# Node statistics of a graph layer: five joined operations per batch of two chunks in place of one aggregate per tile

## The chip, the cores and the metric

The kernel runs on one core of one Trainium2 chip. The metric is the device time of one execution in microseconds (us), and the time of a kernel is the median of its runs. A profiled execution gives a span from its first to its last recorded instruction, and every time below that is not called a median is counted from the start of that span. The engines are named PE (TensorE), DVE (VectorE), ACT (ScalarE), POOL (GpSimd) and SP (SyncE).

## The reference, cut to what matters

Rows are normalised, a graph layer adds messages of 10,000 edges to 20,000 nodes, and a layer of eight experts follows. The change concerns the first normalisation alone, that of the node rows:

```python
def _layernorm(x, axis=-1, eps=1e-05):
    m = jnp.mean(x, axis=axis, keepdims=True)
    v = jnp.var(x, axis=axis, keepdims=True)
    return (x - m) / jnp.sqrt(v + eps)
...
edge_index = jnp.stack([src, dst])
x = x + _L0_gnn_ref(_layernorm(x, axis=-1), edge_attr_3, edge_attr_8, ...)   # x is 20000 x 256
x = x + _L0_ffn_ref(_layernorm(x, axis=-1)[None], ...)[0]
```

`_L0_gnn_ref` returns its first argument plus the aggregated messages, so each node row becomes x + layernorm(x) + update. With a mean m and r = 1/sqrt(v + eps) of each row, that is x times (1 + r) minus m r, to which the update is added later.

## The kernel before

The program has three blocks, one after the other, and all engines meet between them: the edge and node block (0 to 364 us), the routing block and the expert block. The change lies in the first block.

The 20,480 padded node rows are 160 tiles of 128 rows and 256 columns. Eight tiles are a chunk (`CT`), so there are 20 chunks; SP loads each as two halves of four tiles into a ring of six buffers `xin`. Chunks form 11 batches: chunks 0 and 1 are a batch each, and then two chunks are a batch (2 and 3, 4 and 5, to 18 and 19). The 10,000 edges are 20 groups of 512, and group g goes through one step of all engines.

For each chunk, `node_statistics` on DVE takes `bn_stats` of its eight tiles (L684). That operation writes six numbers per row, three for the even and three for the odd columns: a count, a mean (places 1 and 4) and the count times the variance (places 2 and 5). After a wait for the last of them, eight `bn_aggr` (L689) join the halves into a mean and a variance per row in `node_mv`. For each batch the inverse root follows: POOL computes it for batches 0 to 6 (`node_scales`, L475 and L476), DVE itself for batches 7 to 10 (`own_node_rstd`, L696 to L706, eleven small operations on 128x16 in which each waits for the one before). `node_coefs` (L715, L716) makes the scale and the bias, and ACT applies them to the rows of the batch (`add_own_rows`, L562) and stores the rows. SP loads a chunk into a buffer once the chunk that was there has been stored.

The order of work is written out by hand, and each engine works through its own list in order. In step g (0 to 7) DVE does `receivers(g)` (L750 to L759), then `messages(g)` (L777 to L798), in whose middle stand the statistics of chunk 2g + 4, then `node_coefs` of the batch with chunk 2g + 2, then the statistics of chunk 2g + 5 and those of edge rows (`edge_statistics`, L736 and L741, which use an aggregate operation as well). Steps 8 to 19 have no node statistics. PE runs, per step, `radial_second` (L633, the weights of the next group into `ps_w`), `radial_first` (L626), `aggregate` (L644) and `transform` (L652). ACT copies the result of `aggregate` (L572, L573) before `transform` can start, and the result of `transform` (L577, L578) after it. POOL gathers edge rows (L451) and scatters updates into the output (L125).

The chain object marks an operation (`mark`: it raises a semaphore of DVE when done) and waits until all marked ones, or all but the last few, are done (`wait(back)`); `link` is a mark and a wait.

Of the kernel before, what the change touches and what calls it, by code (L numbers as in the profile page):

```python
# [21 lines left out]
ALU = mybir.AluOpType  # L22
# [5 lines left out]
I32 = mybir.dt.int32  # L28
U32 = mybir.dt.uint32

P = 128
D = 256
MUL = 64
NN, NE = 20000, 10000
GT = 4
# [4 lines left out]
EG = -(-NE // GR)  # L40
# [27 lines left out]
EPS = 1e-5  # L68
# [127 lines left out]
def edge_and_node_block(nc, io, x1, shared, writes, constants, early):  # L196
# [11 lines left out]
    with ExitStack() as ctx:  # L208
# [15 lines left out]
        edge_sq = sb("edge_sq", [P, EG * GT, 3])  # L224
        edge_len = sb("edge_len", [P, EG * GT])
        root = sb("root", [P, EG * GT])
        root_bits = sb("root_bits", [P, EG * GT], I32)
        root_t = sb("root_t", [P, EG * GT])
        root_u = sb("root_u", [P, EG * GT])
        minus_half = sb("minus_half", [P, 2 * CT])  # L230
        edge_dir = sb("edge_dir", [P, EG * GT, 3])
# [4 lines left out]

        xin = [shared[:, h * CT * D:(h + 1) * CT * D].rearrange("p (t d) -> p t d", d=D) for h in range(2)]
        xin += [sb(f"xin{h}", [P, CT, D]) for h in range(2, RING)]
        node_stats = [sb(f"node_stats{h}", [P, CT, 6]) for h in range(2)]
        node_mv = [sb(f"node_mv{h}", [P, 2 * CT, 2]) for h in range(2)]  # L240
        node_var = sb("node_var", [P, 2 * CT])
        own_var = sb("own_var", [P, 2 * CT])
        own_bits = sb("own_bits", [P, 2 * CT], I32)
        own_root = sb("own_root", [P, 2 * CT])
        own_t = sb("own_t", [P, 2 * CT])
        own_u = sb("own_u", [P, 2 * CT])
        dst_groups = sb("dst_groups", [EG, GR], I32)
        last_row = sb("last_row", [EG, 1], I32)
        last_chunk = sb("last_chunk", [EG, 1], I32)
# [193 lines left out]
        def _(pool):  # L443
# [23 lines left out]

            def node_scales(n):
                m = CT * len(BATCHES[n])
                pool.wait_ge(node_mv_ready, BATCHES[n][-1] + 1)  # L470
                if n:
                    pool.wait_ge(node_rstd_ready, n)
                if n >= 2:
                    pool.wait_ge(node_coef_ready, n - 1)
                chain.link(nc.gpsimd.tensor_scalar(node_var[:, :m], node_mv[n % 2][:, :m, 1], EPS, None, ALU.add))  # L475
                nc.gpsimd.tensor_tensor(node_rstd[n % 2][:, :m], node_var[:, :m], minus_half[:, :m],  # L476
                                        ALU.pow).then_inc(node_rstd_ready, 1)

# [193 lines left out]
        def _(v):  # L672
# [3 lines left out]
            def node_statistics(c):  # L676
                n = BATCH[c]
                first = CT * (c - BATCHES[n][0])
                if c >= 2:
                    v.wait_ge(node_mv_ready, c - 1)  # L680
                for a in range(2):
                    v.wait_ge(x_in[c % RING][a], 16 * (c // RING + 1))
                    for t in range(GT):
                        ins = nc.vector.bn_stats(node_stats[c % 2][:, a * GT + t], xin[c % RING][:, a * GT + t])  # L684
                chain.link(ins)
                if n >= 2:
                    v.wait_ge(node_coef_ready, n - 1)
                for t in range(CT):
                    ins = nc.vector.bn_aggr(node_mv[n % 2][:, first + t], node_stats[c % 2][:, t])  # L689
                ins.then_inc(node_mv_ready, 1)  # L690

            def own_node_rstd(n):
                m = CT * len(BATCHES[n])
                stt = nc.vector.scalar_tensor_tensor
                v.wait_ge(node_mv_ready, BATCHES[n][-1] + 1)
                chain.link(ts(own_var[:, :m], node_mv[n % 2][:, :m, 1], EPS, None, ALU.add))  # L696
                chain.link(ts(own_bits[:, :m], own_var[:, :m].bitcast(I32), 1, None, ALU.logical_shift_right))
                chain.link(ts(own_root[:, :m].bitcast(I32), own_bits[:, :m], -1.0, float(MAGIC), ALU.mult, ALU.add))
                for i in range(3):
                    chain.link(stt(out=own_t[:, :m], in0=own_root[:, :m], scalar=-0.5, in1=own_var[:, :m], op0=ALU.mult,  # L700
                                   op1=ALU.mult))
                    chain.link(tt(own_u[:, :m], own_t[:, :m], own_root[:, :m], ALU.mult))
                    if i < 2:
                        chain.link(stt(out=own_root[:, :m], in0=own_u[:, :m], scalar=1.5, in1=own_root[:, :m],
                                       op0=ALU.add, op1=ALU.mult))
                nc.vector.scalar_tensor_tensor(out=node_rstd[n % 2][:, :m], in0=own_u[:, :m], scalar=1.5,  # L706
                                               in1=own_root[:, :m], op0=ALU.add,
                                               op1=ALU.mult).then_inc(node_rstd_ready, 1)

            def node_coefs(n):  # L710
                m = CT * len(BATCHES[n])
                if n >= BY_POOL:
                    own_node_rstd(n)
                v.wait_ge(node_rstd_ready, n + 1)
                ts(node_scale[n % 4][:, :m], node_rstd[n % 2][:, :m], 1.0, None, ALU.add)  # L715
                nc.vector.scalar_tensor_tensor(out=node_bias[n % 4][:, :m], in0=node_mv[n % 2][:, :m, 0], scalar=-1.0,  # L716
                                               in1=node_rstd[n % 2][:, :m], op0=ALU.mult,
                                               op1=ALU.mult).then_inc(node_coef_ready, 1)

# [121 lines left out]

            def directions():
                stt = nc.vector.scalar_tensor_tensor
                chain.link(ts(root_bits[:], edge_len[:].bitcast(I32), 1, None, ALU.logical_shift_right))
                chain.link(ts(root[:].bitcast(I32), root_bits[:], -1.0, float(MAGIC), ALU.mult, ALU.add))
                for _ in range(4):
                    chain.link(stt(out=root_t[:], in0=root[:], scalar=-0.5, in1=edge_len[:], op0=ALU.mult, op1=ALU.mult))
                    chain.link(tt(root_u[:], root_t[:], root[:], ALU.mult))
# [1074 lines left out]
```

## Time and profile before

| what | us |
|---|---|
| median of 3 runs | 1419.08 (1413.65 to 1420.54) |
| the profiled execution, its own time | 1418.93 |
| its span | 1417.1 |
| DVE busy over the span | 1005.7 (71%) |
| PE busy over the span | 1220.0 (86%) |
| edge and node block | 0 to 364 |
| from there to the end of the span | 1053 |

The busy shares are averages over blocks that have different limits, so the stretches of the first block are read apart. "Idle before" stands behind a row in brackets in the views in order of time, with what ended it. The clock column is the share of full speed that TensorE was granted, where 1.00 is 2.4 GHz and 0.50 is 1.2 GHz.

### The profile page before, as it was taken

The page shows a single profiled execution, that of the slowest core. Times are in us where ns is not written, and L with a number is a line of the kernel's source. Part 1 is how long each engine was busy: PE and PEld are TensorE (multiplying, and loading weights), DVE is VectorE, ACT ScalarE, POOL GpSimd, SP SyncE. Part 2 cuts the span into 40 slices and gives each one's busy share as a digit, 9 for nine tenths or more (in the row PEclk, how much of TensorE's full clock was granted, in tenths as well). Part 3 has the DMA queues.
Part 4 walks back from the last instruction along what each step waited for, and adds up shares of the span by engine and source line. Part 5 has one row for each costly group of instructions (what it writes and reads, how often), then busy time and mean ns, then how long its engine had stood idle before and what let it go on. Part 6 is the DMA issues. An engine that isn't in the chain of part 4 may idle for free.

```text
span 1417.1 us, 26819 instructions
## 1 busy us (share of the span) xinstructions
PE 1220.0 (86%) x7869; PEld 1068.4 (75%) x7870; DVE 1005.7 (71%) x2164; ACT 954.8 (67%) x2127; POOL 1006.8 (71%) x913
## 2 busy tenths in 40 slices
PE   2487678888899146999999999999999999999995
PEld 0244344555565036999999999999999999999995
DVE  7999997998799894756657555755755575556754
ACT  3789897886566364767667666766666776666673
POOL 6888778876588205767778767777776787678874
PEclk9977766999999587999999999999999999999998
DMA  9789996555667003533434333433423352233333
GB/s 326 224 277 284 275 219 168 74 77 111 183 211 266 2 10 95 111 45 47 110 45 84 75 46 46 109 49 49 111 46 44 46 116 46 45 48 52 53 54 40
DMA packets 131810, 153.02 MB, mean 108 GB/s; under 512 B 17218, under 2 KB 118658, under 8 KB 131606
## 3 DMA queue, kind: packets, MB, share of 16 engines
q0 software_dynamic: 51328, 64.07, 28.8%
q1 hardware_dynamic: 58758, 66.60, 14.6%
q10 hardware_dynamic: 21648, 21.49, 4.5%
q8 instruction: 29, 0.48, 0.2%
q14 instruction: 47, 0.39, 0.1%
HBM read 98.30 MB, written 53.81 MB: 107 GB/s over the span
## 4 chain that ended last, share of the span: by engine, by line
PE 56%; issue 2%; ACT 2%; POOL 1%; DMA 1%; DVE 0%; ACTq 0%; POOLq 0%
PE f_ps_y L1713 28%; PE f_ps_h L1701 26%; PE f_ps_x L1691 2%; ACT y_all L1651 1%; DMA sg<-stat_rows,idx_now 1%; ACT h_hi L1640 0%; ACT h_all L1641 0%; POOL xg L1446 0%; POOL sg L1452 0%; ACT f_xn L1625 0%; POOL out L1585 0%; DVE clean_end L1828 0%; DVE clean_end L1827 0%; ACT f_xn L1602 0%; DVE y_sum L1808 0%
## 5 line engine op out<-in xcount | busy, mean ns | idle before, releaser
L1640 ACT ACTIVATE h_hi<-f_ps_h,c_b 128x384 fp32r<-128x384 f32 (+1 forms) x416 | 236.4, 568 | 267.3 <-PE f_ps_h L1701 267.3
L1751 DVE TENSOR_TENSOR h_lo<-h_all,h_hi 128x768 fp32r<-128x768 f32 (+1 forms) x208 | 184.2, 885 | 255.8 <-ACT h_all L1641 255.1
L1713 PE MATMUL f_ps_y<-w_hi,h_hi 128*128 128x256 f32 x1136 | 325.4, 286 | 0.0
L1713 PE MATMUL f_ps_y<-w_hi,h_lo 128*128 128x256 f32 x1136 | 320.5, 282 | 0.0
L1713 PE MATMUL f_ps_y<-w_lo,h_hi 128*128 128x256 f32 x1136 | 319.2, 281 | 0.0
L1563 POOL DMA_INDIRECT out<-clean,put_now x156 | 257.1, 1648 | 56.7 <-issue 47.0
L1701 PE MATMUL f_ps_h<-x_hi,w_hi 128*128 128x384 f32 (+1 forms) x832 | 270.9, 326 | 9.4 <-issue 3.4
L1446 POOL DMA_INDIRECT xg<-out,idx_now x156 | 186.8, 1197 | 127.2 <-issue 119.6
L1701 PE MATMUL f_ps_h<-x_lo,w_hi 128*128 128x384 f32 (+1 forms) x832 | 268.0, 322 | 0.0
L1701 PE MATMUL f_ps_h<-x_hi,w_lo 128*128 128x384 f32 (+1 forms) x832 | 268.0, 322 | 0.0
L1641 ACT ACTIVATE h_all<-f_ps_h,c_b 128x384 f32<-128x384 f32 (+1 forms) x416 | 237.6, 571 | 0.0
L1452 POOL DMA_INDIRECT sg<-stat_rows,idx_now x156 | 189.6, 1216 | 47.9 <-issue 47.9
L1713 PEld LDWEIGHTS f_ps_y<-w_lo,h_hi 128*128 128x128 f32 x1136 | 215.4, 190 | 0.0
L1713 PEld LDWEIGHTS f_ps_y<-w_hi,h_hi 128*128 128x128 f32 x1136 | 213.3, 188 | 0.5 <-DVE h_lo L1751 0.3
L1713 PEld LDWEIGHTS f_ps_y<-w_hi,h_lo 128*128 128x128 f32 x1136 | 213.3, 188 | 0.0
L1701 PEld LDWEIGHTS f_ps_h<-x_hi,w_hi 128*128 128x128 f32 x832 | 157.2, 189 | 13.9 <-issue 8.4
L1701 PEld LDWEIGHTS f_ps_h<-x_lo,w_hi 128*128 128x128 f32 x832 | 157.5, 189 | 0.0
L1701 PEld LDWEIGHTS f_ps_h<-x_hi,w_lo 128*128 128x128 f32 x832 | 157.2, 189 | 0.0
L633 PE MATMUL ps_w<-fc,hidden 64*128 64x320 f32 x160 | 68.6, 587 | 57.9 <-DVE tmp_h L792 57.1
L644 PEld LDWEIGHTS ps_agg<-same,msg 128*128 128x128 f32 x320 | 67.4, 227 | 66.7 <-issue 57.1
L644 PE MATMUL ps_agg<-same,msg 128*128 128x512 f32 (+3 forms) x320 | 113.1, 514 | 1.6 <-ACT late_rows L578 1.6
L125 POOL DMA_INDIRECT out<-rows,upd_row x48 | 85.0, 1772 | 28.4 <-DMA out<-rows,upd_row 14.8
(241 smaller groups left out, 2270.3 us busy)
## 6 DMA issues: line engine op xcount, KB each, us to landing
shared<-out SPq DMA_DIRECT2D x40, 512.0 KB, 4.2
w_raw<-in_w SPq DMA_DIRECT2D x16, 1024.0 KB, 5.2
xin<-in_x SPq DMA_DIRECT2D x24, 512.0 KB, 7.9
out<-xin ACTq DMA_DIRECT2D x24, 512.0 KB, 5.4
shared<-in_x SPq DMA_DIRECT2D x16, 512.0 KB, 5.3
out<-shared ACTq DMA_DIRECT2D x16, 512.0 KB, 5.0
dst_row<-in_dst SPq DMA_DIRECT2D x20, 256.0 KB, 4.9
xg<-out,idx_now POOLq DMA_INDIRECT x156
```

What stands on the lines that cost most here:

```text
L125: nc.gpsimd.indirect_dma_start(out, bass.IndirectOffsetOnAxis(self.upd_row[:, GT * g + t:GT * g + t + 1].bitcast(U32), 0), rows[:, t, :], ...
L633: ins = nc.tensor.matmul(ps_w[:, t, :5 * MUL], hidden[:, t * P:(t + 1) * P], fc2[:], start=True, stop=True)
L644: ins = nc.tensor.matmul(ps_agg[:, c, t * P:], msg[g % 2][:, t].rearrange("p u j -> p (u j)")[:, c::2], same[g % 2][t][:], start=t == 0, s ...
L1446: return nc.gpsimd.indirect_dma_start(self.xg[:, i, :], None, self.out, bass.IndirectOffsetOnAxis(idx[:, i, 0:1].bitcast(U32), 0), bounds_ ...
L1452: return nc.gpsimd.indirect_dma_start(self.sg[:, i, :], None, self.stat_rows, bass.IndirectOffsetOnAxis(idx[:, i, 1:2].bitcast(U32), 0), b ...
L1563: nc.gpsimd.indirect_dma_start(out, bass.IndirectOffsetOnAxis(put_now[:, i:i + 1].bitcast(U32), 0), clean[:, i, :], None, bounds_check=ROW ...
L1640: nc.scalar.activation(h_hi[:, f, :n * P], ps_h[:, f % SLOTS, :n * P], ACT.Relu, bias=b1[:, e, f:f + 1])
L1641: nc.scalar.activation(h_all[f // 2 % 2][:, f % 2, :n * P], ps_h[:, f % SLOTS, :n * P], ACT.Relu, bias=b1[:, e, f:f + 1]).then_inc(h_taken, 1)
L1691: ins = nc.tensor.transpose(ps_x[:, c, i * P:(i + 1) * P], xn[:, i, c * P:(c + 1) * P], ident[:])
L1701: ins = nc.tensor.matmul(ps_h[:, f % SLOTS, :tiles * P], weights[s][:, w], x[:, c, :tiles * P], start=n == 0, stop=n == 5)
L1713: ins = nc.tensor.matmul(ps_y[:, i], x[:, f, i * P:(i + 1) * P], weights[s][:, w], start=i != 1 and f == 0 and n == 0, stop=f == KF - 1 an ...
L1751: tt(h_lo[:, pair, :n * P], h_all[j % 2][:, :, :n * P], h_hi[:, pair, :n * P].bitcast(F32), ALU.subtract).then_inc(h_lo_ready, 1)
```

## The change

The aggregate operations of the node statistics go away, 160 in all. In their place `joined_halves` runs once per batch, on the six numbers of all 16 tiles at a time (8 in batches 0 and 1), and works out from the half means a and b and the half sums of squares: the gap a - b, the sum of the squares, the gap squared, the sum a + b, and from these four times the variance. The factors 1/4 and -1/2 that this leaves over are put into operations that were there already: the additions of EPS in `node_scales` and `own_node_rstd` become a multiplication and an addition, and the -1 in the bias becomes -0.5. The scratch tiles are existing ones under other names. The wait for `bn_stats` stands behind the last chunk of a batch alone, and the semaphore `node_mv_ready` counts batches where it counted chunks. `root_bits` shares the memory of `root_t`, in code that runs once at the start.

```diff
-        node_stats = [sb(f"node_stats{h}", [P, CT, 6]) for h in range(2)]
-        node_mv = [sb(f"node_mv{h}", [P, 2 * CT, 2]) for h in range(2)]
+        node_stats = [sb(f"node_stats{h}", [P, 2 * CT, 6]) for h in range(2)]
+        node_sum = [sb(f"node_sum{h}", [P, 2 * CT]) for h in range(2)]
+        node_spread = [sb(f"node_spread{h}", [P, 2 * CT]) for h in range(2)]
...
+        half_gap, half_squares, square = own_t, own_u, own_root
...
             def node_scales(n):
                 m = CT * len(BATCHES[n])
-                pool.wait_ge(node_mv_ready, BATCHES[n][-1] + 1)
+                pool.wait_ge(node_mv_ready, n + 1)
...
-                chain.link(nc.gpsimd.tensor_scalar(node_var[:, :m], node_mv[n % 2][:, :m, 1], EPS, None, ALU.add))
+                chain.link(nc.gpsimd.tensor_scalar(node_var[:, :m], node_spread[n % 2][:, :m], 0.25, EPS,
+                                                   ALU.mult, ALU.add))
...
             def node_statistics(c):
                 n = BATCH[c]
                 first = CT * (c - BATCHES[n][0])
-                if c >= 2:
-                    v.wait_ge(node_mv_ready, c - 1)
+                if n >= 2:
+                    v.wait_ge(node_mv_ready, n - 1)
                 for a in range(2):
                     v.wait_ge(x_in[c % RING][a], 16 * (c // RING + 1))
                     for t in range(GT):
-                        ins = nc.vector.bn_stats(node_stats[c % 2][:, a * GT + t], xin[c % RING][:, a * GT + t])
-                chain.link(ins)
+                        ins = nc.vector.bn_stats(node_stats[n % 2][:, first + a * GT + t],
+                                                 xin[c % RING][:, a * GT + t])
+                if c == BATCHES[n][-1]:
+                    chain.link(ins)
+                    joined_halves(n)
+
+            def joined_halves(n):
+                m = CT * len(BATCHES[n])
+                halves = node_stats[n % 2]
                 if n >= 2:
                     v.wait_ge(node_coef_ready, n - 1)
-                for t in range(CT):
-                    ins = nc.vector.bn_aggr(node_mv[n % 2][:, first + t], node_stats[c % 2][:, t])
-                ins.then_inc(node_mv_ready, 1)
+                chain.mark(tt(half_gap[:, :m], halves[:, :m, 1], halves[:, :m, 4], ALU.subtract))
+                chain.mark(tt(half_squares[:, :m], halves[:, :m, 2], halves[:, :m, 5], ALU.add))
+                chain.wait(1)
+                chain.mark(tt(square[:, :m], half_gap[:, :m], half_gap[:, :m], ALU.mult))
+                tt(node_sum[n % 2][:, :m], halves[:, :m, 1], halves[:, :m, 4], ALU.add)
+                chain.wait()
+                nc.vector.scalar_tensor_tensor(out=node_spread[n % 2][:, :m], in0=half_squares[:, :m],
+                                               scalar=4 / D, in1=square[:, :m], op0=ALU.mult,
+                                               op1=ALU.add).then_inc(node_mv_ready, 1)
...
-                nc.vector.scalar_tensor_tensor(out=node_bias[n % 4][:, :m], in0=node_mv[n % 2][:, :m, 0], scalar=-1.0,
+                nc.vector.scalar_tensor_tensor(out=node_bias[n % 4][:, :m], in0=node_sum[n % 2][:, :m], scalar=-0.5,
```

DVE's list before, in step 0, from the middle of the messages to the edge statistics (names as in the code, a number behind a name is the buffer's):

```order
L785 TENSOR_TENSOR tmp_a<-y0 128x256 x3
L684 BN_STATS node_stats0<-xin4 128x6 x8
L689 BN_AGGR node_mv1<-node_stats0 128x2 x8
L790 TENSOR_TENSOR tmp_d<-tmp_f,ps_w 128x256
L792 TENSOR_TENSOR tmp_h<-tmp_a,ps_w 128x768
L793 TENSOR_TENSOR tmp_g<-tmp_b,tmp_c 128x768
L795 TENSOR_TENSOR msg0<-tmp_e,tmp_d 128x256
L798 TENSOR_TENSOR msg0<-tmp_g,tmp_h 128x256x3
L715 TENSOR_SCALAR node_scale2<-node_rstd0 128x16
L716 SCALAR_TENSOR_TENSOR node_bias2<-node_mv0,node_rstd0 128x16
L684 BN_STATS node_stats1<-xin5 128x6 x8
L689 BN_AGGR node_mv1<-node_stats1 128x2 x8
```

The same place of DVE's list with the change; L698 to L704 are the five new operations, and L731 and L732 are L715 and L716 of before:

```order
L801 TENSOR_TENSOR tmp_a<-y0 128x256 x3
L687 BN_STATS node_stats1<-xin4 128x6 x8
L806 TENSOR_TENSOR tmp_d<-tmp_f,ps_w 128x256
...
L732 SCALAR_TENSOR_TENSOR node_bias2<-node_sum0,node_rstd0 128x16
L687 BN_STATS node_stats1<-xin5 128x6 x8
L698 TENSOR_TENSOR own_t<-node_stats1 128x16
L699 TENSOR_TENSOR own_u<-node_stats1 128x16
L701 TENSOR_TENSOR own_root<-own_t 128x16
L702 TENSOR_TENSOR node_sum1<-node_stats1 128x16
L704 SCALAR_TENSOR_TENSOR node_spread1<-own_u,own_root 128x16
```

The statistics of chunk 4 are followed by the messages at once, and behind those of chunk 5 five operations stand where eight stood; the lists of ACT, PE, POOL and SP keep their order.

## Rows read from the trace of the kernel before

**Rows 1.** Busy time of each engine by stretch, x instructions; clock, DMA share, GB/s.

```profile
core 0: us, PE busy (x) PEld busy (x) DVE busy (x) ACT busy (x) POOL busy (x), PEclk, DMA share, GB/s
39.00:200.00 161.00, 110.58 (x308) 60.96 (x309) 158.11 (x596) 136.11 (x285) 125.22 (x106) 0.78 0.91 255
226.00:250.00 24.00, 20.26 (x60) 12.89 (x61) 14.50 (x48) 15.15 (x35) 19.89 (x16) 0.64 0.56 119
250.00:364.00 114.00, 96.17 (x407) 62.07 (x405) 97.61 (x244) 84.41 (x178) 78.19 (x48) 0.99 0.52 81
364.00:462.00 98.00, 95.47 (x638) 58.74 (x639) 93.93 (x194) 66.81 (x117) 83.47 (x200) 1.00 0.77 238
```

**Rows 2.** DVE's waits, 0 to 345 us: for whom, total us, times, longest us.

```profile
DVE tmp_d L777 <- PE ps_w L633: 16.0, 6, 7.5
DVE edge_stats L736 <- DMA rows<-in_x,src: 2.8, 1, 2.8
```

**Rows 3.** DVE in order of time, step 2, chunk 8: start us, us, what, xcount.

```profile
86.28 2.70 DVE L684 BATCH_NORM_STATS2 node_stats<-xin 128x6 f32<-128x256 f32 x8
89.02 0.64 DVE L689 BATCH_NORM_AGGREGATE node_mv<-node_stats 128x2 f32<-128x6 f32 x8
89.58 0.39 DVE L790 TENSOR_TENSOR tmp_d<-tmp_f,ps_w 128x256 f32<-128x256 f32 x1
```

**Rows 4.** DVE in order of time, step 7: own inverse root, coefficients, chunk 19.

```profile
194.01 0.17 DVE L700 SCALAR_TENSOR_TENSOR own_t<-own_root,own_var 128x16 f32<-128x16 f32 x1
194.22 0.17 DVE L702 TENSOR_TENSOR own_u<-own_t,own_root 128x16 f32<-128x16 f32 x1
...
195.34 0.17 DVE L715 TENSOR_SCALAR node_scale<-node_rstd 128x16 f32<-128x16 f32 x1
195.42 0.17 DVE L716 SCALAR_TENSOR_TENSOR node_bias<-node_mv,node_rstd 128x16 f32<-128x16 f32 x1
195.50 2.70 DVE L684 BATCH_NORM_STATS2 node_stats<-shared 128x6 f32<-128x256 f32 x8
```

**Rows 5.** Lines 684, 689, 702: count, ns min/median/max, first and last start us, shape.

```profile
L684 DVE BATCH_NORM_STATS2 node_stats<-shared x64: 397/408/423, 12.0 to 197.8; 128x6 f32<-128x256 f32 x64
...
L689 DVE BATCH_NORM_AGGREGATE node_mv<-node_stats x160: 147/149/183, 14.7 to 198.7; 128x2 f32<-128x6 f32 x160
...
L702 DVE TENSOR_TENSOR own_u<-own_t,own_root x12: 174/175/249, 151.9 to 204.8; 128x16 f32<-128x16 f32 x12
```

**Rows 6.** ACT's L562: its waits, 60 to 230 us (total, times); then chunk 16.

```profile
  DVE node_bias L716: 7.7, 5
...
195.62 2.57 ACT L562 ACTIVATE xin<-xin,node_bias,node_scale 128x256 f32<-128x256 f32 x5 [1.99 <-DVE node_bias L716]
```

**Rows 7.** PE's transforms and DVE's messages in order of time, from 228 us.

```profile
228.57 3.78 PE L652 MATMUL ps_agg<-lin,agg 128*128 128x128 f32 x16 [4.84 <-ACT agg L573]
237.02 0.49 DVE L777 TENSOR_TENSOR tmp_d<-y 128x256 f32<-128x256 f32 x1 [7.49 <-PE ps_w L633]
247.41 2.05 PE L652 MATMUL ps_agg<-lin,agg 128*128 128x128 f32 x16 [1.16 <-ACT agg L573]
...
258.94 2.05 PE L652 MATMUL ps_agg<-lin,agg 128*128 128x128 f32 x16 [1.60 <-ACT agg L573]
```

**Rows 8.** PE busy (x), granted clock, DMA share, GB/s in stretches of 5 us.

```profile
230.00:235.00 5.00, 5.00 (x17) 0.50 0.84 169
...
245.00:250.00 5.00, 3.84 (x24) 1.00 0.53 91
```

**Rows 9.** SP's loads of chunk 19, two halves: issue times, then time to landing.

```profile
L366 SPq DMA_DIRECT2D shared<-in_x x2: 373/373/373, 172.8 to 179.2; - x2
...
DMA to landing us min/median/max: 4.5/6.4/8.2
```

**Rows 10.** POOL in order of time: scatter of group 15, then the next block's start.

```profile
321.71 1.54 POOL L125 DMA_INDIRECT out<-xin,upd_row  x1 [3.94 <-issue]
...
364.21 0.10 POOL L1099 MEMSET power<- 128x8 f32 x1 [10.63 <-POOLq L208]
```

More of the change, by code:

```diff
@@ L226, in edge_and_node_block @@
         root = sb("root", [P, EG * GT])
-        root_bits = sb("root_bits", [P, EG * GT], I32)
         root_t = sb("root_t", [P, EG * GT])
+        root_bits = root_t[:].bitcast(I32)
         root_u = sb("root_u", [P, EG * GT])
@@ L694, in own_node_rstd @@
                 stt = nc.vector.scalar_tensor_tensor
-                v.wait_ge(node_mv_ready, BATCHES[n][-1] + 1)
-                chain.link(ts(own_var[:, :m], node_mv[n % 2][:, :m, 1], EPS, None, ALU.add))
+                v.wait_ge(node_mv_ready, n + 1)
+                chain.link(ts(own_var[:, :m], node_spread[n % 2][:, :m], 0.25, EPS, ALU.mult, ALU.add))
                 chain.link(ts(own_bits[:, :m], own_var[:, :m].bitcast(I32), 1, None, ALU.logical_shift_right))
@@ L843, in directions @@
                 stt = nc.vector.scalar_tensor_tensor
-                chain.link(ts(root_bits[:], edge_len[:].bitcast(I32), 1, None, ALU.logical_shift_right))
-                chain.link(ts(root[:].bitcast(I32), root_bits[:], -1.0, float(MAGIC), ALU.mult, ALU.add))
+                chain.link(ts(root_bits, edge_len[:].bitcast(I32), 1, None, ALU.logical_shift_right))
+                chain.link(ts(root[:].bitcast(I32), root_bits, -1.0, float(MAGIC), ALU.mult, ALU.add))
                 for _ in range(4):
```

## Prediction

> **What bounds the kernel now.** I read the busy times by stretch first, because the change lies in the first block and an average over the span hides it. From 39 to 200 us DVE is busy 158.11 of 161.00 us, ACT 136.11, POOL 125.22 [rows 1]. The view of waits confirms that DVE is the bound there: the largest item, 16.0 us for `ps_w`, comes after 226 us [rows 2, 7], and no wait of that view falls between 40 and 226 us. So each microsecond that leaves DVE's list in steps 0 to 7 moves the later steps forward.
>
> From 226 to 250 us DVE is busy 14.50 of 24.00 us [rows 1]. PE and ACT hand work to each other there: `transform` waits for ACT's copy, the next `ps_w` follows the transform, and DVE waits 7.49 us for that [rows 7]. From 250 us on such a round takes 11.53 us (from 247.41 to 258.94) [rows 7]. This loop was set going by ACT's row work, which on chunk 16 waited for DVE's coefficients until 195.62 us [rows 6]. An earlier coefficient moves the loop, and with it the end of the block. Behind it POOL stands idle 10.63 us before the routing block starts [rows 10], and in that block DVE is busy 93.93 of 98.00 us [rows 1]. Nothing there starts at a set time, so I let a shift of the block's end pass through to the end of the kernel.
>
> **The change part by part.** The eight aggregates of a chunk cost less than their durations say. One lasts 149 ns [rows 5], but eight lie within 0.64 us, and the next instruction starts 0.56 us after the first of them [rows 3]. Operations that don't wait for each other overlap, and follow 0.07 us apart ((0.64 - 0.149) / 7). The wait ahead of them costs something too: eight `bn_stats` take 2.70 us and the last of them 0.41 us [rows 3, 5], so they follow (2.70 - 0.41) / 7 = 0.327 us apart, and a ninth instruction that need not wait could start at 86.28 + 8 x 0.327 = 88.90 us. The aggregates start at 89.02 us, 0.12 us later. A chunk thus pays 0.12 + 0.56 = 0.68 us, and a batch of two 1.36 us.
>
> With the change the first chunk of a batch pays nothing. The second pays the 0.12 us and then the five operations. Nearest to these are DVE's own operations on 128x16: two that depend on each other start 0.21 us apart (194.01, 194.22), two that don't start 0.08 us apart (195.34, 195.42) [rows 4]. The gap starts at 0 and the squares at 0.08; the gap squared waits for the gap, 0.21; the sum follows at 0.29; the last waits for that one, 0.50; the next instruction can start at 0.58. Together 0.70 us a batch, so a batch of two gains 0.66 us, and a batch of one nothing to speak of (0.70 against 0.68).
>
> The new operations read every sixth number, which no small operation of the trace does. L716 reads every second number of `node_mv` and takes the same 0.17 us as its neighbours [rows 4], so I take 0.17. The bounds: at the spacing of the aggregates, 0.07 us, without a wait, the five would take 0.35 us, and a batch would gain 0.89 us. At the longest operation of this shape, 249 ns [rows 5], each ending before the next starts, they take about 1.25 us and a batch gains nothing (1.36 - 0.12 - 1.25). Over eight steps that is 0 to 7.1 us.
>
> Which batches count: the first three lie before step 0. Chunks 0 and 1 gain nothing, and the gain on chunks 2 and 3 goes into the 2.8 us that DVE then waits for gathered rows [rows 2], which POOL issues and which don't come earlier. Steps 0 to 7 hold the eight batches that count. Up to the coefficients at 195.42 us seven of them are done, and the first chunk of the eighth: 7 x 0.66 + 0.68 = 5.3 us. The second chunk of that one (chunk 19) pays 0.02 us more than before.
>
> Edits costed at nothing: the multiplication that joins the addition of EPS is in the same instruction, on POOL and on DVE. `root_bits` changes no instruction's count. One wait moves: POOL's node scales now wait for a batch, but already waited for its last chunk, so nothing is queued longer behind it. On DVE nothing is queued behind the new waits except the edge statistics, and their 0.50 us is in the sum.
>
> What is late next: the loads must keep up. Chunk 19's second half is issued at 179.2 us and lands within 8.2 us, by 187.4 [rows 9], while its statistics start at 195.50 [rows 4]: 8 us of slack against the 1 to 2 us by which two steps shrink. ACT needs its slack: it waited for coefficients five times, 7.7 us in all, between 60 and 230 us, the last time 1.99 us [rows 6]. Steps that shrink by 0.66 us, less than those waits average (7.7 / 7 = 1.1 us per step), leave ACT waiting. POOL still waits 3.94 us before the scatter of group 15 [rows 10], and if that shrinks it has the 10.63 us at the end.
>
> The sum: 1418.93 - 5.3 = 1413.6 us. The profiled execution lies 0.15 us under the median of the runs, 1419.08, so I predict 1413.6 for the median as well.
>
> **The rivals.** *The removed operations are worth their whole durations.* If sixteen aggregates of 149 ns give back 2.38 us a batch and five of 175 ns [rows 5] cost 0.87, a batch gains 1.51 us, eight gain 12.1, and the kernel takes 1406.8 us. Against it speak the eight aggregates within 0.64 us [rows 3], which leave no more than 0.56 us to take back. The Trainium skill states the other side: by the page VectorE: DVE Perf Modes, section The DRAIN you can't avoid, the next operation cannot issue until the pipe is empty, and leaving out semaphores between operations gains nothing. By that rule the sum would be that of this rival; the trace, with its 0.07 us from start to start, doesn't agree. What can bring the kernel to the same place is the clock: from 228.57 to 247.41 us a round of the loop took 18.84 us, with the granted clock at 0.50 (1.2 GHz) while PE was busy without a gap, and at 1.00 after 245 us [rows 7, 8]. If the earlier arrival spares that, it is 18.84 - 11.53 = 7.3 us more, 1406.3 us.
>
> *The gain is absorbed by ACT.* If the work of ACT before chunk 16 doesn't move, only the 1.99 us of its last wait [rows 6] can be gained: 1416.9 us. For it speaks that ACT's busy time is 136.11 of 161 us [rows 1], with waits for PE in the rest; against it that ACT itself waits for DVE over and over. The case that the join does not save what it should, since each of the five waits in full (5 x 0.21 + 0.12 = 1.17 against 1.36 us a batch, 0.2 x 8 = 1.5 us), ends near it, at 1417.4 us.
>
> *Slower, by the clock.* The place is the loop from 228 us. If the lower clock stays for one round more after the change, the loop pays 7.3 us [rows 7] and the kernel takes 1413.6 + 7.3 = 1420.9 us, more than before; two rounds more give 1428.2 us. It decides from 5.3 / 7.3 = 0.7 of a round on. For it: PE fell to 0.50 after waiting 4.84 us for ACT [rows 7], a gap that the change doesn't close. Against it: a uniform shift leaves that gap, and what follows it, as it was.
>
> **How the numbers follow.** Chances: forecast 0.60, with a range of its own from 1411 to 1416; the larger gain (whole durations or a round at full clock) 0.14; absorbed 0.18; slower by the clock 0.08. A measurement of this kernel can tell about 0.5% from no change, 7.1 us, that is below 1412.0 or above 1426.2 us. Faster by more: the 0.14 and a sixth of the forecast's 0.60, its side below 1412.0: 0.24. Slower by more: the two further rounds, half of 0.08: 0.04. Within: the rest, 0.72. The range reaches from the larger gain, 1406.8, to one further slow round, 1420.9.
>
> **What would show each step right or wrong.** In the profile of the changed kernel, the messages should go on about 0.33 us after the start of the last `bn_stats` of a step's first chunk, and the five operations should take some 0.58 us from the first to the next instruction. The start of the receivers of step 8 (200.5 us before) should stand near 195.3, ACT's chunk 16 near 190.3 with a wait for coefficients still ahead of it, and POOL's start of the routing block near 358.9 us. From there on all stretches should be as long as before. If the steps shrink by 1.5 us each, the first rival holds; if ACT's wait ahead of chunk 16 is gone and its start has moved by 2 us, the second; if the round from 228 us has another length, the clock has a part in it. The prediction is wrong if the five operations take over 1.2 us, or the gain at 195 us isn't there at 364 us.

## The result, and the profile after

| | kernel before | changed kernel |
|---|---|---|
| median of 19 runs each, us | 1417.88 (1411.57 to 1420.54) | 1411.94 (1408.98 to 1419.58) |
| ratio, 95% interval | | 0.9972 (0.996 to 0.9984) |
| the profiled execution, us | 1418.93 | 1410.77 |
| its span, us | 1417.1 | 1408.9 |
| start of the routing block on POOL, us | 364.21 [rows 10] | 354.80 |

The changed kernel is 5.9 us faster by the medians and 4.0 us by the ratio of all runs, about 0.3%. The interval of the ratio lies below 1, but the gain is within the 0.5% that counts as no change in the prediction. The forecast was 1413.6 us with 1411 to 1416 as its own range. The total came out near it, but two of the steps under it did not hold, and the rest of this document is about them.

First the busy times by stretch, the columns as in [rows 1]:

```profile
39.00:200.00 161.00, 110.45 (x320) 62.34 (x320) 156.59 (x524) 138.65 (x292) 130.91 (x104) 0.79 0.91 255
226.00:250.00 24.00, 20.80 (x89) 13.65 (x89) 19.71 (x47) 19.21 (x42) 20.62 (x14) 0.97 0.45 94
250.00:364.00 114.00, 96.47 (x428) 63.07 (x427) 95.19 (x245) 80.95 (x167) 88.42 (x57) 0.97 0.58 94
364.00:462.00 98.00, 89.09 (x592) 53.80 (x589) 92.62 (x184) 68.28 (x123) 83.12 (x208) 0.97 0.71 223
```

In the steps DVE is still the full engine, with 524 instructions where it had 596. The second row is a surprise: between 226 and 250 us the granted clock was 0.97 where it had been 0.64.

DVE in order of time in step 2, which answers to [rows 3] (start us, us, what; in brackets the idle time before):

```profile
85.55 2.70 DVE L687 BATCH_NORM_STATS2 node_stats<-xin 128x6 f32<-128x256 f32 x8
88.17 0.40 DVE L806 TENSOR_TENSOR tmp_d<-tmp_f,ps_w 128x256 f32<-128x256 f32 x1
...
91.70 2.70 DVE L687 BATCH_NORM_STATS2 node_stats<-xin 128x6 f32<-128x256 f32 x8
94.44 0.19 DVE L698 TENSOR_TENSOR own_t<-node_stats 128x16 f32<-128x16 f32 x1
94.54 0.18 DVE L699 TENSOR_TENSOR own_u<-node_stats 128x16 f32<-128x16 f32 x1
94.66 0.17 DVE L701 TENSOR_TENSOR own_root<-own_t 128x16 f32<-128x16 f32 x1
94.75 0.18 DVE L702 TENSOR_TENSOR node_sum<-node_stats 128x16 f32<-128x16 f32 x1
94.86 0.17 DVE L704 SCALAR_TENSOR_TENSOR node_spread<-own_u,own_root 128x16 f32<-128x16 f32 x1
94.96 1.40 DVE L752 BATCH_NORM_STATS2 edge_stats<-rows 128x6 f32<-128x256 f32 x4
```

The first chunk of the step hands over 2.62 us after its first `bn_stats` (3.30 before), the second after 3.26. The five operations start 0.09 to 0.12 us apart and occupy 0.52 us together, though each lasts 0.17 to 0.19. The Trainium skill, page VectorE: DVE Perf Modes, section Two Vector instructions with no wait between them, says that a held instruction starts only when every earlier one has finished; by the section The DRAIN you can't avoid, one that is not held starts earlier. The trace agrees with the second, with starts 0.10 us apart for durations of 0.18.

DVE's waits (us in total, times, longest) from 0 to 345 us, and ACT's from 60 to 230 us with the start of chunk 16, for [rows 2] and [rows 6]:

```profile
DVE tmp_d L793 <- PE ps_w L636: 13.6, 6, 5.6
DVE edge_stats L752 <- DMA rows<-in_x,src: 5.5, 2, 4.0
```

```profile
ACT xin L565 <- DVE node_bias L732: 1.9, 3, 1.2
...
ACT shared L565 <- DVE node_bias L732: 0.8, 1, 0.8
...
191.09 2.57 ACT L565 ACTIVATE xin<-xin,node_bias,node_scale 128x256 f32<-128x256 f32 x5 [0.49 <-DVE node_bias L732]
```

ACT's chunk 16 starts 4.53 us earlier than in [rows 6], and its waits for coefficients have shrunk from 7.7 to 2.7 us. DVE's wait for gathered rows has grown from 2.8 to 5.5 us.

PE's transforms, for [rows 7], and the clock, for [rows 8]:

```profile
224.29 3.44 PE L655 MATMUL ps_agg<-lin,agg 128*128 128x128 f32 x16 [4.60 <-ACT agg L576]
...
237.21 2.05 PE L655 MATMUL ps_agg<-lin,agg 128*128 128x128 f32 x16 [1.60 <-ACT agg L576]
...
248.75 2.05 PE L655 MATMUL ps_agg<-lin,agg 128*128 128x128 f32 x16 [1.60 <-ACT agg L576]
```

```profile
225.00:230.00 5.00, 5.00 (x23) 0.78 0.71 160
230.00:235.00 5.00, 5.00 (x16) 1.00 0.71 82
```

The round that follows transform(8) took 12.92 us instead of 18.84, with almost the same pause ahead of it. After that the rounds take 11.54 us as before.

POOL's last write and the start of the routing block, for [rows 10]:

```profile
345.57 1.55 POOL L125 DMA_INDIRECT out<-xin,upd_row  x1 [0.30 <-issue]
354.80 0.10 POOL L1115 MEMSET power<- 128x8 f32 x1 [7.68 <-POOLq L208]
```

PE's transform(19), the last of the block, and its first work of the routing block:

```profile
350.25 2.05 PE L655 MATMUL ps_agg<-lin,agg 128*128 128x128 f32 x16 [1.16 <-ACT agg L576]
355.11 0.61 PE L1221 MATMUL banks<-c_gate_w,mean_of 128*128 128x8 f32 x4 [2.81 <-DVE mean_of L1267]
```

Here POOL came last. The idle time before the routing block is 7.68 us, no longer 10.63, and PE's transform(19) had started at 350.25 us, 4.64 us before the first operation of the routing block on DVE (354.89); in the kernel before it was 3.89.

### The profile page after: what moved, and what is told of

The parts are those of the page before. It is cut to its first block, busy times and chain, and to the rows that moved or that the text cites. A ratio compares the mean times of both kernels' runs of the same rounds, so it can differ in the third digit from the quotient of the medians.

```text
span 1408.9 us, 26705 instructions
## 1 busy us (share of the span) xinstructions
PE 1213.6 (86%) x7869; PEld 1067.7 (76%) x7870; DVE 1001.1 (71%) x2059; ACT 954.3 (68%) x2127; POOL 1015.8 (72%) x913
## 4 chain that ended last, share of the span: by engine, by line
PE 57%; issue 2%; ACT 1%; POOL 1%; DMA 1%; DVE 1%; ACTq 0%; POOLq 0%; DVEq 0%
PE f_ps_y L1729 28%; PE f_ps_h L1717 26%; PE f_ps_x L1707 2%; DMA sg<-stat_rows,idx_now 1%; ACT y_all L1667 0%; ACT h_hi L1656 0%; ACT h_all L1657 0%; POOL xg L1462 0%; POOL sg L1468 0%; ACT f_xn L1641 0%; POOL out L1601 0%; DVE clean_end L1844 0%; DVE clean_end L1843 0%; ACT f_xn L1618 0%; DVE y_sum L1824 0%
## 5 line engine op out<-in xcount | busy, mean ns | idle before, releaser
L636 PE MATMUL ps_w<-fc,hidden 64*128 64x320 f32 x160 | 59.8, 524 | 49.6 <-DVE tmp_h L808 48.8
L530 ACT ACTIVATE y<-y,edge_dir 128x256 f32<-128x256 f32 x240 | 100.0, 498 | 0.7
```

Source lines behind the costliest of these rows:

```text
L530: ins = nc.scalar.activation(y[g % 2][:, t, 1 + i, :], y[g % 2][:, t, 0, :], ACT.Copy, scale=edge_dir[:, GT * g + t, i:i + 1])
L636: ins = nc.tensor.matmul(ps_w[:, t, :5 * MUL], hidden[:, t * P:(t + 1) * P], fc2[:], start=True, stop=True)
```

## The experiments

Three questions: what the join is worth on DVE, whether the shorter round belongs to the change, and what ends the block. The table at the end of this section collects the profiles, one execution of each kernel. The round from transform(8) is the time from the start of transform(8) on PE to that of transform(9). node_bias(8) in the expectations is the batch of chunks 16 and 17, whose coefficients stood at 195.42 us [rows 4].

**The changed kernel again.**

> The changed kernel itself, once more. Theory A (spacing): a step of DVE is about 0.65 us shorter, step 8 starts some 4.5 us earlier than before (near 196 us against 200.5), and this part is the same in every execution; theory C (clock): the round of PE and ACT that begins near 224 us is not of one length, either about 11.5 to 13 us (as in the profile after, 12.9) or up to 19 us (as before, 18.8), and a span with the long one is about 1414 us and one with the short one about 1409 us. Ratio to before 0.996 to 0.998.

Measured: 1412.11 us (1409.6 to 1414.76), ratio 0.997 (0.9956 to 0.9984). The coefficients of chunk 16 stood at 190.30 us, the round from transform(8) took 13.91 us. The saving on DVE repeats, the length of the round does not. One thing differs from the first profile: ACT began chunk 16 at 192.45 us, without waiting for the coefficients, some 2 us after they were there. From 60 to 230 us it had waited 14.4 us for PE, where it had waited 9.5 us in the first profile and 6.8 us in the kernel before.

**The five operations per chunk.**

```
-                if c == BATCHES[n][-1]:
-                    chain.link(ins)
-                    joined_halves(n)
+                chain.link(ins)
+                joined_halves(n, first, c == BATCHES[n][-1])
...
```

> The five operations once per chunk (8 tiles) in place of once per batch. Theory A (spacing): a chunk then pays the 0.12 us wait and about 0.50 us for the five, against 0.12 and 0.56 us with eight aggregates, so a step gains only about 0.1 us, step 8 starts within 1.2 us of before (199.3 to 200.5 us), and the time is within 0.2% of before. Theory B (whole durations): eight aggregates of 149 ns against five operations of about 170 ns gain 0.34 us a chunk, 0.7 us a step, 5.4 us by step 8 (195 us).

Measured: 1415.65 us, ratio 1.0004 (0.9984 to 1.0024). DVE in order of time, first chunk of step 2:

```profile
85.03 2.69 DVE L687 BATCH_NORM_STATS2 node_stats<-xin 128x6 f32<-128x256 f32 x8
87.75 0.17 DVE L698 TENSOR_TENSOR own_t<-node_stats 128x8 f32<-128x8 f32 x1
...
88.25 0.41 DVE L810 TENSOR_TENSOR tmp_d<-tmp_f,ps_w 128x256 f32<-128x256 f32 x1
```

Five operations with two waits take 0.50 us, where eight aggregates take 0.56. By durations they should have been 0.85 against 1.19. So the price of a row of operations is the distance of their starts, and exchanging eight aggregates for five operations is worth little. The gain comes from doing the five once per batch: on 128x16 they take 0.52 us, on 128x8 0.50.

**The aggregates per batch.**

```
...
+                if c != BATCHES[n][-1]:
+                    return
                 chain.link(ins)
...
-                for t in range(CT):
-                    ins = nc.vector.bn_aggr(node_mv[n % 2][:, first + t], node_stats[c % 2][:, t])
+                for t in range(CT * len(BATCHES[n])):
+                    ins = nc.vector.bn_aggr(node_mv[n % 2][:, t], node_stats[n % 2][:, t])
```

> The aggregate operations stay, but all sixteen of a batch stand behind its second chunk, with one wait ahead of them. Theory A (spacing): a batch pays 0.12 + 16 x 0.07 = 1.24 us against 1.36, so step 8 starts about 1.0 us earlier than before (199.5 us). Theory B (whole durations): the same sixteen operations last the same, and only the wait goes, also 1 us. The two agree here; it says how much of the gain is the joining of two chunks under one wait (A: 1.0 of 4.5 us) and how much is the smaller number of operations.

Measured: 1414.52 us, ratio 0.9993 (0.9975 to 1.0012). DVE in order of time, end of step 2's second chunk:

```profile
93.94 1.17 DVE L692 BATCH_NORM_AGGREGATE node_mv<-node_stats 128x2 f32<-128x6 f32 x16
95.02 1.37 DVE L739 BATCH_NORM_STATS2 edge_stats<-rows 128x6 f32<-128x256 f32 x4
```

Sixteen aggregates take 1.08 us, 0.07 apart, and one wait of 0.12 is saved per batch. Six steps became 1.1 us shorter in all, against 3.8 with the change, so the joining of two chunks under one wait is the smaller part of the gain.

**No join at all.**

```
-                    chain.link(ins)
-                    joined_halves(n)
+                    v.sem_inc(node_mv_ready, 1)
...
```

> The join and the wait ahead of it are left out: sum and spread are set once to constants, so the node rows are not normalised by their own statistics. Twice the saving of the change on DVE. Theory A with everything passing through: a batch gains 1.36 us, step 8 starts near 190.5 us (10 us earlier than before, 5.2 earlier than after), and the time is 5 us below the changed kernel's. Theory D (ACT takes over): in the profile after, ACT waits for node coefficients only 2.7 us in four times between 60 and 230 us, the last time 0.49 us; then ACT's chunk 16 starts only 0.5 to 2.7 us earlier than after (188.4 to 190.6 us), and the kernel gains no more than that on the changed one.

Measured: 1410.66 us (1405.49 to 1415.72), ratio 0.9968 (0.995 to 0.9986), hardly below the changed kernel and not the 5 us of the expectation. In its profile the reason is not ACT. ACT's waits for coefficients, and DVE's wait for destination rows, of which the kernel before had none in its steps up to 226 us:

```profile
ACT xin L565 <- DVE node_bias L716: 4.7, 3, 2.3
...
DVE same L750 <- DMA dst_row<-in_dst: 3.7, 2, 2.5
```

ACT's chunk 16 started at 187.88 us, 7.7 us earlier than in [rows 6], and ACT waits more for DVE here (4.7 us) than in the changed kernel (2.7). The undisturbed steps were 1.3 us shorter than before; one of them lost 2.5 us to a load of destination rows, which SP issues. And the round from transform(8) took 18.85 us in this execution, 6 us more than in the changed kernel's profile, so that both reach the routing block within 1.3 us of each other.

**Five products in TensorE's pause, in both kernels; the join twice; the kernel before again.** The products are matrix multiplications that go to a free bank of PSUM and that nobody reads. `STEPS` is 10, so they stand behind aggregate(8):

```
                 aggregate(g)
+                if g == STEPS - 2:
+                    for _ in range(5):
+                        nc.tensor.matmul(ps_fill[:], upper[:, :P], upper[:], start=True, stop=True)
                 transform(g)
```

> The kernel before, with five products of 128x512 that nobody reads, written to a bank of PSUM that is free, behind aggregate(8) on TensorE. They lie in the pause of 4.84 us ahead of transform(8) [rows 7], after which the granted clock was 0.50 for 16 us. Two theories of where the changed kernel's 5 to 8 us come from. Steps: about 0.63 us in each of seven steps, 4.5 us at node_bias(8), and the clock of that stretch is an accident of the execution. Clock: the changed kernel reaches aggregate(8) at another moment and so keeps the clock in the round from transform(8), 12.9 us where the profile of before shows 18.84. If the pause is what the clock falls on, this round takes 11.5 to 13 us here, and the time is 1410 to 1413 us if 18.8 us was the usual round of the kernel before, less below 1417.4 if it was one of several. If the pause has nothing to do with it, the round stays at 18.8 us and the time at 1417.4.

> The changed kernel with the same five products behind aggregate(8), in its pause of 4.6 us. Steps: it stays 4 to 5 us ahead of the kernel before with the same five products, and since the two rounds seen of the changed kernel, 12.9 and 13.9 us, are near the undisturbed 11.5, it gains 0 to 2.5 us on 1412.1: 1409.6 to 1412.1. Clock: with both rounds alike the two kernels with the five products lie within 2 us of each other. If the products only delay transform(8), it is 0.5 to 3 us slower than 1412.1.

> The five operations of a batch are done twice, with a wait between, in place of once. Steps: each of the seven steps takes 0.52 us and one wait of 0.12 us more, 0.64 us in all, so node_bias(8) comes 4.5 us later than in the changed kernel, at 195.4 us, where it was in the kernel before; time 1416 to 1417.5, if the rounds from transform(8) are as in the kernel before, and no less than 1414. Clock: the operations themselves matter little, 1412 to 1413.5. ACT has under 1 us of waiting left in the steps of the changed kernel and more here, so it would hide none of it.

> The kernel before, once more. Steps: node_bias(8) at 195.4 us within 0.6 us, whatever the round from transform(8) takes; if that round is 18.8 us again, it belongs to the kernel, and if it is between 11.5 and 17, to the execution. Clock: 18.8 us within 0.5.

Measured: the kernel before with the products 1413.06 us, ratio 0.9988 (0.9973 to 1.0003); the changed kernel with them 1413.35 us, ratio 0.9985 (0.9966 to 1.0004); the join twice 1416.01 us, ratio 1.0004 (0.9988 to 1.0019). The kernel before again gave 1411.03 us in its one run. With the products the two kernels lie within 0.3 us of each other: that is what the theory of the clock had expected of this pair, and the 4 to 5 us of the theory of the steps did not appear. PE in order of time in the kernel before again:

```profile
228.03 2.05 PE L652 MATMUL ps_agg<-lin,agg 128*128 128x128 f32 x16 [3.56 <-ACT agg L573]
...
239.56 2.05 PE L652 MATMUL ps_agg<-lin,agg 128*128 128x128 f32 x16 [1.59 <-ACT agg L573]
```

So the unchanged kernel has executions with a round of 11.53 us too. A long round belongs to the execution, not to the kernel alone. DVE in order of time with the join done twice, in step 2:

```profile
94.23 0.19 DVE L699 TENSOR_TENSOR own_t<-node_stats 128x16 f32<-128x16 f32 x1
94.33 0.18 DVE L700 TENSOR_TENSOR own_u<-node_stats 128x16 f32<-128x16 f32 x1
...
94.66 0.17 DVE L705 SCALAR_TENSOR_TENSOR node_spread<-own_u,own_root 128x16 f32<-128x16 f32 x1
94.87 0.19 DVE L699 TENSOR_TENSOR own_t<-node_stats 128x16 f32<-128x16 f32 x1
```

DVE's steps are then those of the kernel before (six of them 123.02 us, the mean of the kernel before): the 0.64 us from the start of the first pass to that of the second are paid in full. The total is that of the kernel before as well, with a ratio of 1.0004 where the changed kernel has 0.997. So work of the size of the gain, put back on DVE, does reach the end of the kernel.

In the changed kernel with the products the round was 11.53 us, and yet it gained nothing. PE around the products (recorded as ten instructions), then PE and POOL at the block's end:

```profile
218.42 4.46 PE L675 MATMUL ps_fill<-upper 128*128 128x512 f32 x10
222.79 2.05 PE L656 MATMUL ps_agg<-lin,agg 128*128 128x128 f32 x16
...
347.38 2.05 PE L656 MATMUL ps_agg<-lin,agg 128*128 128x128 f32 x16 [1.16 <-ACT agg L577]
359.66 0.60 PE L1225 MATMUL banks<-c_gate_w,mean_of 128*128 128x8 f32 x2 [10.23 <-DVE mean_of L1271]
```

```profile
350.13 1.55 POOL L125 DMA_INDIRECT out<-xin,upd_row  x1 [0.30 <-issue]
359.35 0.10 POOL L1119 MEMSET power<- 128x8 f32 x1 [7.68 <-POOLq L208]
```

transform(19) was 13.0 us earlier than in the kernel before, but POOL's last write ended at 351.68 us, and the block closed 7.68 us behind it, as in the changed kernel. The other engines waited 8.2 us longer for that than in the kernel before. POOL's last write came 4.6 us later than in the changed kernel's first profile (350.13 against 345.57), and single writes took longer: its 48 writes from `rows` in that profile, then here (busy us, mean ns; idle time before):

```profile
L125 POOL DMA_INDIRECT out<-rows,upd_row x48 | 81.0, 1687 | 23.3 <-issue 15.3 <-DMA out<-rows,upd_row 8.0
L125 POOL DMA_INDIRECT out<-rows,upd_row x48 | 96.5, 2011 | 27.3 <-issue 13.3 <-DMA out<-rows,upd_row 12.5 <-ACT rows L582 1.1
```

That gave theory Q (for POOL's queue) of the last four runs.

**POOL's queue shortened.** In both kernels, with and without the products; the messages of edge groups 10 and 11 are missing from the results:

```
+        if g in (10, 11):
+            for t in range(GT):
+                pool.dma_start(self.aside[GT * (g - 10) + t:GT * (g - 10) + t + 1], rows[0:1, t, :]).then_inc(scattered[g % 2], 16)
+            return
         for t in range(GT):
             nc.gpsimd.indirect_dma_start(
...
```

> The changed kernel with the five idle products in TensorE's pause, and POOL's queue of writes shortened: the eight indirect writes of edge groups 10 and 11 are replaced by eight writes of one row each to a place that nobody reads, so that the messages of these two groups are missing from the result. Theory Q: the block ends at the later of two chains, transform(19) plus 3.9 us and POOL's last write plus 7.7 us, and in the kernel with the five products POOL came last by 8.2 us (its profile: transform(19) at 347.38, routing at 359.44). Eight writes at about 1.85 us with their 0.3 us of issue taken off, POOL is about 14 us earlier: routing at 351.3, time 351.3 + 1053.3 + 1.9 = 1406.5 us, 5 to 7 below the same kernel with all writes. Rival: POOL has room, as the prediction had it from its 10.63 us of idle time, and the time stays at 1413.4.

> The kernel before with the same two edits (the messages of edge groups 10 and 11 are missing from its result). Its transform(19) was at 353.3 with the products in the pause, so by theory Q and the steps' 4.5 us routing starts at 355.9 to 357.2 and the time is 1411 to 1412.5 us: 4 to 5.5 us over the changed kernel with the same edits, ratio between the two 0.996 to 0.997, with less spread than in any pair so far. Rival (the join's gain doesn't reach the end): the two within 1.5 us of each other.

> The changed kernel with the shortened queue of writes alone (the messages of edge groups 10 and 11 are missing from the result). Theory Q: where the round from transform(8) was short in the changed kernel, POOL ended the block or was near it (0.75 us late in one profile, in time in the other), so 0.5 to 2.5 us below 1412: 1409.5 to 1411.5, and its shortest runs, by which POOL was the bound, below 1406. Rival: 1412 and the same shortest runs, 1408 to 1409.

> The kernel before with the shortened queue alone (the messages of edge groups 10 and 11 are missing from the result). Theory Q: its chain of messages ends 4.5 us later, so POOL ends the block in fewer executions, those with a short round: 0 to 1 us below the kernel before, ratio 0.9993 to 1.0, and 4 to 6 us over the changed kernel with the shortened queue. Rival: the two changed alike, by under 0.5 us, and their distance as without the edit, 0.997.

| | median, us | runs | lowest to highest | ratio to the kernel before |
|---|---|---|---|---|
| changed, products, short queue | 1407.21 | 7 | 1406.49 to 1410.89 | 0.9945 (0.9926 to 0.9964) |
| before, products, short queue | 1412.31 | 12 | 1410.90 to 1413.79 | 0.9969 (0.9957 to 0.998) |
| changed, short queue | 1409.40 | 12 | 1407.98 to 1417.36 | 0.9959 (0.9941 to 0.9976) |
| before, short queue | 1417.53 | 12 | 1412.84 to 1420.93 | 1.0007 (0.999 to 1.0025) |

POOL in order of time in the first of these:

```profile
338.10 2.03 POOL L130 DMA_INDIRECT out<-xin,upd_row  x1 [0.30 <-issue]
350.77 0.10 POOL L1124 MEMSET power<- 128x8 f32 x1 [10.64 <-POOLq L213]
```

The idle time is 10.64 us again, and the block ends 3.89 us after transform(19), so POOL no longer ends it. The time fell by 6.1 us against the same kernel with all writes (1413.35), by 0.4% in the ratios to the kernel before, and its runs spread over 4.4 us where they had spread over 11.4. The edit takes memory traffic away as well, but in the kernel before it gained nothing by itself (1.0007), which speaks against traffic as the reason. Theory Q holds for this kernel. With the products in the pause and POOL out of the way the two kernels stand 5.1 us apart by their medians, 1412.31 against 1407.21, and 3.4 us by their ratios (0.9969 and 0.9945); every run of the changed kernel lies below every run of the other. The runs of the kernel before then spread over 2.9 us, where they spread over 8.1 with the short queue alone. The clock is not wholly steady even so: in the profile of the kernel before with both edits three of the later rounds took 12.7 to 12.8 us in place of 11.53, in the changed kernel's one, and this makes 2.4 of the 7.7 us between their transform(19). Several expectations missed: the shortest run of the changed kernel with the short queue was 1407.98, not below 1406, its distance from the kernel before was 8.1 us, not 4 to 6, and the kernel before with the short queue was not 0 to 1 us faster than without.

The profiles side by side, in us (six steps: from the coefficients of chunks 4 and 5 to those of 16 and 17; block's end: from the start of transform(19) to the routing block's first operation on DVE):

| kernel | coefficients of 16, 17 | six steps | round from transform(8) | block's end |
|---|---|---|---|---|
| before | 195.42 | 122.95 | 18.84 | 3.89 |
| before, again | 194.86 | 123.19 | 11.53 | 3.89 |
| before, products | 194.69 | 122.94 | 12.79 | 3.89 |
| before, products, short queue | 195.00 | 122.83 | 11.54 | 3.89 |
| before, short queue | 194.57 | 123.21 | 18.93 | 3.89 |
| changed | 190.89 | 119.13 | 12.92 | 4.64 |
| changed, again | 190.30 | 120.10 | 13.91 | 3.89 |
| changed, products | 189.77 | 119.70 | 11.53 | 12.06 |
| changed, products, short queue | 189.29 | 119.15 | 11.53 | 3.89 |
| changed, short queue | 189.63 | 118.98 | 13.72 | 3.89 |
| five operations per chunk | 193.87 | 122.55 | 12.95 | 3.89 |
| aggregates per batch | 192.75 | 121.91 | 16.02 | 3.89 |
| join twice | 193.99 | 123.02 | 13.15 | 3.89 |
| no join | 187.46 | 117.71 | 18.85 | 3.91 |

## Why the prediction was right, and where it was wrong

*DVE bounds the steps.* Right. Each change to DVE's list moved the coefficients in the direction and near the size of what it took off or put on; only without the join were 2.5 us lost to a load.

*The price of the aggregates.* Right: 0.07 us apart, and a wait of 0.12. The rival with whole durations (12.1 us) fell with the five operations per chunk, which by durations would have gained 0.34 us a chunk and gained about 0.06.

*The five operations.* Mis-sized a little: 0.52 us, not 0.58. The working let the last one wait for the sum; it waits for the gap squared only and starts 0.20 us after that. Reading every sixth number costs at most 0.02 us (0.17 to 0.19 for an operation). Other parts of a step became some 0.08 us longer, so a step shrank by 0.64 us in the first profile, against 0.66, and by 0.60 in the means of five profiles each.

*The sum.* 5.3 us by the coefficients of chunk 16; the profile showed 4.53, and the means of the five profiles of the kernel before and of the changed kernel, with or without products and short queue, 194.91 and 189.98, differ by 4.9. In the first profile most of the gain of step 0 went into a second wait for gathered rows, of 1.45 us; behind it DVE was only 0.13 us ahead of the kernel before (57.35 against 57.48). The prediction had counted that cover for the batch before step 0 only. In other executions the loads of destination rows come into view between 39 and 226 us: 1.6 us of waiting in the changed kernel's second profile, 3.7 without the join. The 8 us of slack in the prediction were read from the loads of node chunks [rows 9], which are another row of SP's queue.

*ACT.* Right in the main, but its slack was read as larger than it is. In the first profile ACT still waited 0.49 us for the coefficients of chunk 16, in the second it came 2 us after them. In the same two sets of five profiles it began that chunk at 195.10 and 190.82 us on the mean, so 4.3 of the 4.9 us pass through it. The rival that only 1.99 us can be gained fell; that ACT never takes a part of the gain did not hold.

*"From there on all stretches should be as long as before."* Wrong. The step took the round of 18.84 us [rows 7] as a property of the kernel. Over the profiles without the products it took 11.53 to 18.93 us, in the kernel before 18.84 and 11.53, and 18.93 with the short queue. With TensorE's pause filled it took 11.53, 11.53, 11.54 and 12.79, where nine of the ten profiles without took 12.92 or more, which speaks for the pause having a hand in it. The pause's length alone does not tell the round: with the aggregates per batch a pause of 3.67 us was followed by 16.02 us, in the changed kernel again one of 7.10 us by 13.91. What decides it stays open. The profile's 8.2 us between the two kernels are thus 4.3 from the steps, as they arrive at transform(8) (228.57 against 224.29), and 5.9 from a shorter round, less 0.75 at the block's end and 1.25 us behind it. The routing block, which was to start near 358.9 us, started at 354.80. The rival with the clock had the right price, 7.3 us, but the change need not bring it: in the kernel before it comes and goes between executions, and the changed kernel's own profiles show 12.92 and 13.91.

*POOL has 10.63 us to spare.* Wrong, and the passage to the end rested on this step too. In both profiles in which POOL came last, 7.68 us still lay between its last write and the next block, so this much is the block's closing; 10.63 - 7.68 = 2.95 us were to spare. In the first profile POOL was 0.75 us late, in the one with the products 8.2. In three of the other twelve (the changed kernel again, the kernel before with the products, no join) the idle time was 8.8 us, which leaves 1.1. A short round alone does not make POOL the last: in the kernel before again, with 11.53 us, 2.95 us were left. Where POOL ends the block a faster DVE gains less.

*The passage to the end.* Right in size within what the runs can tell. With the products and the short queue, 3.4 us by the ratios and 5.1 by the medians stand against 4.9 on DVE. The ratio of all runs, 0.9972, makes 4.0 us of 1417.88, with 2.3 to 5.7 by its interval, and both the 4.9 us on DVE and the 4.3 that pass through ACT lie in it. That the median came within 1.7 us of the forecast is partly luck: single executions gain or lose more than that by the round from transform(8) and by POOL, and neither was in the sum.

Open: whether the change also makes the short round more frequent. With the short queue alone the kernels were 8.1 us apart by their medians, 3 more than with the products; by their ratios it is 6.8 against 3.4 us, and the intervals are too wide to tell the two apart. Open too is why single writes on POOL take anything from 1.53 to 3.81 us; no run was made on it. A version in which a third group of writes goes behind the block's end was not tried, and no kernel with the whole result was measurably faster than the changed one.

## What to carry to other kernels

Price a row of small operations by the distance of their starts in the trace and add what the waits between them cost there; another instruction in each place saves little, one row over twice the width in place of two rows saves a whole row. Before a stretch with a low granted clock is taken as given, look at it in a second execution. And an engine's idle time at a block's end is slack only after what the block's closing takes is subtracted: look for an execution in which that engine came last.

## What the runs showed of the hardware that was not expected

The same stretch of the same kernel ran at either level of TensorE's clock: in the profile of before the granted clock was 0.50 from 228 to 244 us (1.2 GHz) with PE busy throughout, after a pause of 4.84 us; in its second profile it was 1.00 (2.4 GHz) there, after a pause of 3.56 us. Ahead of the pause, from 210 to 215 us, it was 0.50 in both. In the changed kernel with the five products in the pause it was 0.50 from 210 to 215 us as well and 1.00 from 220 to 240 us:

```profile
220.00:225.00 5.00, 5.00 (x24) 1.00 0.71 187
225.00:230.00 5.00, 5.00 (x16) 1.00 0.60 141
```

A wait between two small operations on DVE has a price that shows: in the kernel with the join twice the first operation of the second pass started 0.21 us after the last of the first pass, where operations without a wait between them start 0.09 to 0.10 us apart. The Trainium skill, page VectorE: DVE Perf Modes, section The DRAIN you can't avoid, reports that a semaphore after each of eight copies cost nothing extra; these small operations show 0.11 us.
